# The negated, scaled mean of the node stage's layer norm: from one VectorE operation to two GpSimd operations

## The diff under test

GpSimd computes zero minus the mean before its addition, and multiplies that by the root after the power. VectorE's `x_bias` is gone. Three of VectorE's early `x_moments` get a wait on the root of an earlier block.

```diff
+        zeros4 = sb("zeros4", [P, R])
...
+            nc.gpsimd.memset(zeros4[:, :], 0.0).then_inc(ident_ready, 1)
...
             def rsqrts(n, b, lo, hi):
 
+                if lo == 0:
+                    nc.gpsimd.tensor_tensor(xbias[:, b, :], zeros4[:, :], xmv[:, b, :, 0], ALU.subtract).then_inc(centred, 1)
                 nc.gpsimd.tensor_tensor(rsqrt2[:, b, lo:hi], moments[:, b, lo:hi, 1], guard[:, b, lo:hi], ALU.add).then_inc(guarded, 1)
                 pool.wait_ge(guarded, n + 1)
                 nc.gpsimd.tensor_tensor(rsqrt2[:, b, lo:hi], rsqrt2[:, b, lo:hi], nhalf[:, lo:hi], ALU.pow).then_inc(rsqrt_ready, 1)
+                if lo == 0:
+                    pool.wait_ge(centred, n + 1)
+                    pool.wait_ge(rsqrt_ready, n + 1)
+                    nc.gpsimd.tensor_tensor(xbias[:, b, :], xbias[:, b, :], xrstd[:, b, :], ALU.mult).then_inc(xbias_ready, 1)
...
                 dve.wait_ge(xstats_ready, k + 1)
+                if isinstance(k, int) and 2 <= k <= 4:
+                    dve.wait_ge(rsqrt_ready, k - 1)
                 nc.vector.memset(wait_mark[:, 0:1], 0.0)
...
-            def x_bias(k, j):
-
-                b = j % 2
-                dve.wait_ge(rsqrt_ready, k + 1)
-                if not isinstance(k, int) or k >= 2:
-                    dve.wait_ge(xn_ready, k - 1)
-                nc.vector.scalar_tensor_tensor(out=xbias[:, b, :], in0=xmv[:, b, :, 0], scalar=-1.0, in1=xrstd[:, b, :],
-                                               op0=ALU.mult, op1=ALU.mult).then_inc(xbias_ready, 1)
...
-                if live(k, 3):
-                    x_bias(k + 3, j + 3)
...
-            x_bias(0, 0)
-            x_bias(1, 1)
...
-            x_bias(2, 2)
```

More of the change, by code:

```diff
@@ L209, in gnn_layer @@
         loaded = sem("weights_loaded")
-        NIDENT = 13
+        NIDENT = 14
         ident_ready = sem("ident_ready")
@@ L220, in gnn_layer @@
         xbias_ready = sem("xbias_ready")
+        centred = sem("centred")
         e_xbias_ready = sem("e_xbias_ready")
```

## The computation

```python
h = jnp.maximum(_layernorm(x, axis=-1), 0.0)      # x: 100000 x 256
x = x + _L0_gnn_ref(h, src, dst, ...)             # 25000 edges

# _layernorm: (x - mean) / sqrt(var + 1e-5)
# _L0_gnn_ref, for every node; rst is zero where no edge ends:
skip = feat @ Wskip + bskip
gate = sigmoid(concatenate([skip, rst, skip - rst]) @ Wg + bg)
rst  = gate * skip + (1.0 - gate) * rst
rst  = (rst - mu) * rsqrt(var + 1e-05) * ln_scale + ln_bias
rst  = where(rst > 0, rst, prelu_alpha * rst)
```

## The kernel as it stood

| what | value |
| --- | --- |
| time, median of 3 runs | 2186.9 us (2186.42 to 2188.48) |
| profiled execution, its time | 2190.24 us |
| its span | 2187.9 us |
| busy, whole span | PE 93%, VectorE (DVE) 94%, ScalarE (ACT) 81%, GpSimd (POOL) 65% |
| busy, 500 to 700 us (node stage) | PE 191.95, DVE 199.28, ACT 198.93, POOL 122.16 us of 200 |
| granted TensorE clock, 500 to 700 us | 1.00 |

### One profiled run, no edit

The page is one execution under the profiler, slowest core; times in us unless marked ns, Lnnn a source line. Parts: engine busy times, 40 slices in busy tenths (PEclk is TensorE's granted clock), DMA queues, the critical chain, the costliest instruction groups (busy, mean ns, idle before and its releaser), DMA issues. The chain is left out here.

```text
span 2187.9 us, 41203 instructions
## 1 busy us (share of the span) xinstructions
PE 2038.2 (93%) x9823; PEld 1437.6 (66%) x9823; DVE 2049.7 (94%) x6456; ACT 1769.8 (81%) x4576; POOL 1423.8 (65%) x1747
## 2 busy tenths in 40 slices
PE   2999999999999999999997999999999999999991
PEld 1777777777777767777764666666666666666661
DVE  6899999999999999999996799999999999999986
ACT  2999999999999999999986566767666676667662
POOL 1556656656566565665886577777777777777734
PEclk9999999999999999999998999999999999999995
DMA  4499999999999999999997323333333333333311
GB/s 145 123 274 279 280 268 280 278 282 272 279 276 277 273 272 277 280 275 277 300 282 181 117 86 110 109 110 105 104 104 110 111 106 107 98 111 107 111 60 48
DMA packets 124231, 412.66 MB, mean 189 GB/s; under 512 B 22056, under 2 KB 23638, under 8 KB 124130
## 3 DMA queue, kind: packets, MB, share of 16 engines
q0 software_dynamic: 56592, 177.02, 37.6%
q1 hardware_dynamic: 67538, 234.61, 28.3%
HBM read 259.34 MB, written 155.48 MB: 190 GB/s over the span
## 5 line engine op out<-in xcount | busy, mean ns | idle before, releaser
L1377 PE MATMUL y_ps<-wd_sb,hTe 128*128 128x257 f32 x3136 | 791.5, 395 | 0.0
L1377 PEld LDWEIGHTS y_ps<-wd_sb,hTe 128*128 128x128 f32 x3136 | 567.0, 191 | 149.9 <-issue 84.2
L1164 ACT ACTIVATE xn<-xt,xbias,rsqrt 128x256 f32<-128x256 f32 x784 | 406.6, 589 | 34.3 <-DVE xbias L580 29.5
L428 POOL TENSOR_TENSOR rsqrt<-rsqrt,nhalf 128x8 f32<-128x8 f32 (+1 forms) x200 | 328.5, 1643 | 15.6
L426 POOL TENSOR_TENSOR rsqrt<-moments,guard 128x8 f32<-128x8 f32 (+1 forms) x200 | 43.6, 218 | 416.5 <-DVE moments L571 412.8
L1202 ACT ACTIVATE prodT<-y_ps 128x256 f32<-128x256 f32 x784 | 287.6, 371 | 11.7 <-PE y_ps L1377 11.7
L562 DVE BATCH_NORM_STATS2 xstats<-xt 128x6 f32<-128x256 f32 x784 | 274.4, 414 | 9.6 <-DMA xt<-in_x 9.6
L530 POOL DMA_INDIRECT out_rows<-ut,idx_b x197 | 248.6, 1262 | 53.0 <-issue 53.0
L1267 ACT COPY vs<-y_ps 128x528 f32<-128x528 f32 x197 | 117.5, 596 | 188.2 <-PE y_ps L1449 117.0
L660 DVE TENSOR_TENSOR wy<-y_ps,lns_bc 128x514 f32<-128x514 f32 x392 | 248.3, 675 | 11.6 <-ACT prodT L1202 11.6
L500 POOL DMA_INDIRECT xt<-in_x,idx_b x197 | 215.3, 1093 | 59.6 <-issue 58.2
(11 more groups left out here) (187 smaller groups left out, 3939.1 us busy)
## 6 DMA issues: line engine op xcount, KB each, us to landing
xt<-in_x SPq DMA_DIRECT2D x196, 512.0 KB, 6.7
ut<-in_x POOLq DMA_DIRECT2D x100, 512.0 KB, 7.2
out_rows<-ut SPq DMA_DIRECT2D x100, 512.0 KB, 6.0
vs<-in_x POOLq DMA_DIRECT2D x96, 512.0 KB, 6.8
out_rows<-vs SPq DMA_DIRECT2D x96, 512.0 KB, 5.6
states<-acc SPq DMA_DIRECT2D x49, 536.0 KB, 3.4
xt<-in_x,idx_b POOLq DMA_INDIRECT x197, 2.9
out_rows<-ut,idx_b POOLq DMA_INDIRECT x197, 2.5
```

Source lines behind the costliest of these rows:

```text
L428: nc.gpsimd.tensor_tensor(rsqrt2[:, b, lo:hi], rsqrt2[:, b, lo:hi], nhalf[:, lo:hi], ALU.pow).then_inc(rsqrt_ready, 1)
L1164: last = nc.scalar.activation(xn[:, b, r * F:(r + 1) * F], xt[:, j % XS, r * F:(r + 1) * F], ACT.Identity, bias=xbias[:, b, r:r + 1], scal ...
L1377: last = nc.tensor.matmul(y_ps[:, r, 0:F + 1], hT[:, b, (C * r + c) * P:(C * r + c + 1) * P], wd_sb[:, c, :], start=False, stop=(c == C - 1))
```

## On the chip

Run time stayed within half a per cent, up by 0.39%.

The changed kernel takes 2195.2 us (median of 7 runs, 2194.84 to 2198.71); the kernel before took 2187.72 us in 7 runs. The ratio is 1.0039 with a 95% interval of 1.0027 to 1.0051: 7.5 us slower.

What follows compares the result with a forecast made beforehand. The prediction took VectorE and ScalarE as both full, bound in a loop of two blocks of 11.27 us. About 12 us lost over 196 blocks, less perhaps 6 us, gave about +6 us: 2193 us, range 2178 to 2207 us.

Steps and rivals of the forecast that it cites:

- VectorE's relief: Node stage, VectorE: taking the bias off frees about 0.07 us of its order, though the bias's record is 0.16 us.
- GpSimd's longer way to the root: GpSimd, node stage: two operations added on the way to the normalization, which then begins 0.19 us later, at 625.61.
- a loop of two blocks: Node stage: moments, GpSimd's addition and power, normalization, squares, VectorE's second multiplication, next moments; 11.27 us, 5.63 us a block.
- +0.12 us for two blocks: Node-stage loop: normalization delay 0.19 us minus 0.07 us freed on VectorE, 0.06 us a block.
- the 12 us for 196 blocks: Node stage: the loop's 0.06 us a block over 196 blocks, about 12 us lost.
- The 6 us of longer blocks: Node stage: blocks averaged 5.67 us against 5.63; part of VectorE's excess may go with the bias, perhaps 6 us.
- The strongest way to the other side: GpSimd's multiplication takes 0.20 us, normalization starts hardly later, the excess goes too: 2178 us; chance of faster 0.26.

## Looking back

### Why the prediction was right in its total, and where its sum was off

The main cause of the measured 7.5 us is the subtraction's place. It stands ahead of the addition and the power, so the root starts later: 0.52 us from the end of the moments to the start of the power, against 0.36 us before. VectorE's row scaling waits for that root, and power, row scaling, statistics and moments make a loop of one block: 5.645 us, with no slack. With that one line moved behind the addition the kernel took 2180.69 us and not 2195.2: 14.5 us, which turns the loss into a gain of 7.5 us. Over 160 blocks in the middle of the stage it took 900.29 us and not 912.58. The whole account, beside 2188.2 us for the kernel before: with no bias made anywhere 2175.97 us, with GpSimd's two operations in the better order 2180.69 us, and with the subtraction moved ahead of the addition 2195.2 us. VectorE's relief is worth 12.3 us, the two operations cost 4.7 us, and the order of two lines costs 14.5 us.

- **Direction and cause.** The prediction said that GpSimd's longer way to the root costs more than VectorE gets back. That held.
- **The path was wrong.** The prediction let the delay reach VectorE through ScalarE's normalization and the last square's sum, in a loop of two blocks. With the multiplication taken out and the subtraction left, the normalization started 0.12 us earlier, and two blocks still took 11.30 us (11.29 in the changed kernel). VectorE's second multiplication did not lengthen either: both halves together take 1.26 us in the changed kernel (from 624.13), 1.27 us before (from 628.49). The delay goes straight from the power to VectorE's row scaling, which starts 0.19 to 0.21 us behind the power's end in the steady blocks that were read. Before the change it started 0.34 us behind, and VectorE's bias ahead of it 0.27 us, so there was a slack of some 0.07 us, and the prediction did not look at this wait.
- **VectorE's relief** was priced at 0.07 us in a loop of two blocks, so 0.035 us a block. With no bias made anywhere the kernel took 2175.97 us, 12.3 us under the kernel before, which is 0.06 us a block in 196 blocks, and the row scaling starts 1.19 us behind the combine's start. Little of that is ScalarE's: with GpSimd's multiplication left in and the subtraction taken out, the normalization starts 2.39 us behind the addition, as before (2.40), and the kernel still took only 2177.44 us. In the changed kernel the row scaling starts 1.28 us behind the combine's start: the relief of some 0.07 us turned into a wait of some 0.09 us for the root, and the usual block went from 5.635 to 5.645 us. With VectorE's operation put back beside GpSimd's the kernel took 2202.31 us, 7.1 us more, of which 2.5 us in the profile lie behind the node stage; so without the relief the loss would be larger.
- **The subtraction** was priced at 0.20 us, its record. It delays the addition by 0.15 us only (618.65 to 618.80): here the addition, which does not wait for the subtraction, starts before the subtraction's record ends.
- **The multiplication** was priced at 0.33 us, from GpSimd's other multiplication, and takes 0.20. From root to normalization it is then 0.38 us against 0.46 us before, so the normalization starts about 0.08 us later behind the moments, not 0.19 us. The sum's +0.12 us for two blocks came out as +0.02 us, and the 12 us for 196 blocks as about 2 us in the 160 blocks.
- **The 6 us of longer blocks that were to go with VectorE's bias** did not go. Two of the eight blocks in a turn of the loop are longer than the others, before and after. A turn of eight blocks takes 45.53 us (601.94 to 647.47, starts of the power) against 45.45 (600.55 to 646.00). In a long block VectorE waits 0.18 us for the power.
- **What the sum did not hold** is the rest of the stage, where the multiplication counts too: without it the kernel took 2189.96 us, 5.2 us less. In a block near the end of the stage, where GpSimd also issues the first gathers of the edge stage, it ends a gather 0.42 us after the moments are there, and ScalarE waits 0.42 us for the multiplication; over the 19 blocks of that stretch the changed kernel loses 2.1 us. The first blocks lose 1.3 us and the last ones 0.7 to 2.0 us. Two odd blocks in the middle cost about 0.9 us more than the one odd block before in one pair of profiles, and nothing more in the other.

So the forecast of 2193 us was right in direction and near in size, but its size was partly luck: a cost in the steady blocks that was too high (12 us for about 2) and a return that never came (6 us) cancelled, and losses at the ends of the stage filled the rest. The strongest way to the other side, a multiplication of 0.20 us with the longer blocks gone and 2178 us, had its first half come true; its second did not.

What stays open is why GpSimd's issue ahead of one DMA takes 2.35 us at the same block in both profiles of the changed kernel, what delays the part behind the node stage by 2.5 us where VectorE also makes the bias, and what makes the last eight blocks swing by over 1 us (60.44 and 61.69 us) between two profiles of the kernel before.

### What to carry to other kernels

An operation that is given to an engine with idle time should not stand ahead of the one result that others wait for: find where that engine waits anyway, and put it there. Here the same two operations were worth 7.5 us of loss or 7.5 us of gain, by the order of two lines. Price a small operation by how much it shifts the start of the next one, not by its record, and look for blocks in which the helper engine has other duties: GpSimd's 122 busy us of 200 hid those in which it had no pause.

### What was not expected of the hardware

The same small GpSimd operation takes 0.20 us or more, depending on what VectorE does beside it. In the kernel before, GpSimd's own multiplication (332 ns) lay beside VectorE's row scaling, which reads two tensors from SBUF (626.30 to 626.63 us beside 625.30 to 626.57); in the changed kernel GpSimd comes to it later, beside VectorE's statistics, which read one (622.70 to 622.90 beside 622.13 to 623.53), and it takes 200 ns. With the subtraction removed, the new multiplication runs into the combine, which reads two as well (timeline of that kernel, 617 to 634 us):

```profile
623.46 1.27 DVE L664 SCALAR_TENSOR_TENSOR ut<-neg,onemalpha_bc,ut 128x1024 f32<-128x1024 f32 x1
...
624.39 0.40 POOL L434 TENSOR_TENSOR xbias<-zeros,rsqrt 128x4 f32<-128x4 f32 x1
...
629.02 1.28 DVE L664 SCALAR_TENSOR_TENSOR ut<-neg,onemalpha_bc,ut 128x1024 f32<-128x1024 f32 x1
...
630.03 0.33 POOL L434 TENSOR_TENSOR xbias<-zeros,rsqrt 128x4 f32<-128x4 f32 x1
```

It starts at different distances from the combine's end, and both times it ends 0.06 us behind it (624.79 after 624.73, 630.36 after 630.30); GpSimd's own multiplication in the kernel before ended 0.06 us behind the row scaling (626.63 after 626.57). So in these rows the small operation does not end before VectorE's long one does. The Trainium skill, "GPSIMD Engine Reference", section "1. Specifications", states that GpSimd's SBUF interfaces are shared with VectorE, with contention against VectorE instructions that have two SBUF inputs. The trace agrees: 0.40 and 0.33 us beside the combine, 0.20 us beside the statistics. With the subtraction removed the root comes well before the combine's end, and the multiplication gains nothing from that; in the changed kernel it starts 0.05 us ahead of that end (620.89 to 621.09, the combine ends at 620.94) and takes its bare 0.20 us.

The order of the two matters. The power in the usual block starts ahead of the combine (619.08 and 619.66), and both keep their usual lengths, 1.66 and 1.28 us. In the odd block the power starts 0.23 us behind the combine's start (729.27 and 729.04) and takes 2.57 us: 0.91 us more than usual, where the combine had 1.04 us to run. The small multiplication above took 0.20 and 0.13 us more than its 0.20 us where the combine had 0.34 and 0.27 us to run. In all three the delay is 0.13 to 0.14 us less than what was left of the combine.
